# Low part of the second weight's blocks: subtraction on VectorE in place of GpSimd

**Profiler page.** One profiled execution on the slowest core, in us unless ns is written; L12 is line 12 of the kernel. 1 busy time (PEld: TensorE's weight loads), 2 busy tenths in 40 slices (PEclk: granted clock), 3 DMA queues, 4 the chain that ended last, 5 costly groups with the idle time before them and its releaser, 6 DMA issues. The chain is left out here.

```text
span 1887.7 us, 20427 instructions
## 1 busy us (share of the span) xinstructions
PE 1713.5 (91%) x7500; PEld 1377.1 (73%) x7500; DVE 1144.1 (61%) x1403; ACT 725.9 (38%) x1163; POOL 877.1 (46%) x633
## 2 busy tenths in 40 slices
PE   4679999988999998999966899999799999899995
PEld 2568888876777776888655788888677777678884
DVE  4973343339889899216398533433589898981134
ACT  4454343433434334213535543434234334341133
POOL 2464675533444458123225646755344444752222
PEclk9889999999999998999987999999999999999997
DMA  6216333364423000311223443333922310001112
GB/s 239 90 57 222 109 114 109 115 256 167 156 79 123 1 0 23 113 55 45 91 117 127 165 158 96 121 98 105 375 98 90 134 68 1 1 23 45 45 45 89
DMA packets 79058, 196.59 MB, mean 104 GB/s; under 512 B 6640, under 2 KB 6768, under 8 KB 78960
## 3 DMA queue, kind: packets, MB, share of 16 engines
q1 hardware_dynamic: 78432, 195.30, 29.5%
q10 hardware_dynamic: 528, 0.00, 0.0%
HBM read 144.94 MB, written 50.33 MB: 103 GB/s over the span
## 5 line engine op out<-in xcount | busy, mean ns | idle before, releaser
L493 POOL TENSOR_TENSOR wr_l<-wq,wr_h 128x512 fp32r<-128x512 f32 x224 | 314.8, 1406 | 337.5 <-ACT wr_h L642 337.5
L486 POOL TENSOR_TENSOR wr_l<-raw,wr_h 128x512 fp32r<-128x512 f32 x224 | 307.1, 1375 | 284.9 <-ACT wr_h L628 284.8
L1039 DVE TENSOR_TENSOR hr_l<-hq,hr_h 128x512 fp32r<-128x512 f32 x224 | 261.0, 1171 | 78.1 <-ACT hr_h L656 78.0
L642 ACT ACTIVATE wr_h<-wq 128x512 fp32r<-128x512 f32 x224 | 141.5, 632 | 380.0 <-PE A L1318 188.9
L628 ACT ACTIVATE wr_h<-raw 128x512 fp32r<-128x512 f32 x224 | 141.0, 631 | 327.1 <-PE C L1318 131.3
L1316 PE MATMUL A<-wr_h,hr_h 128*128 128x512 f32 x448 | 181.2, 405 | 33.9 <-DVE hr_l L1039 28.4
L1316 PE MATMUL C<-wr_h,hr_h 128*128 128x512 f32 x448 | 180.6, 403 | 23.7 <-DVE hr_l L1039 17.2
L504 POOL TENSOR_TENSOR w_lo<-raw,w_hi 128x1024 fp32r<-128x1024 f32 x32 | 77.8, 2430 | 258.6 <-ACT w_hi L676 258.6
L1316 PE MATMUL A<-act_h,wr_h 128*128 128x512 f32 x448 | 177.6, 396 | 18.7 <-ACT upart L779 13.4
L1316 PE MATMUL C<-act_h,wr_h 128*128 128x512 f32 x448 | 177.5, 396 | 14.8 <-POOL wr_l L486 14.8
L1318 PE MATMUL A<-wr_h,hr_l 128*128 128x512 f32 x448 | 178.3, 398 | 0.0
(11 more groups left out here) (168 smaller groups left out, 3112.6 us busy)
## 6 DMA issues: line engine op xcount, KB each, us to landing
raw<-slabs SPq DMA_DIRECT2D x96, 512.0 KB, 4.1
hidden<-stage SPq DMA_DIRECT2D x128, 256.0 KB, 2.7
wq<-w SPq DMA_DIRECT2D x32, 1024.0 KB, 5.9
hq<-hidden SPq DMA_DIRECT2D x32, 1024.0 KB, 8.4
accp<-x SPq DMA_DIRECT2D x16, 512.0 KB, 13.6
x_mid<-accp SPq DMA_DIRECT2D x16, 512.0 KB, 4.9
acc<-x_mid SPq DMA_DIRECT2D x16, 512.0 KB, 8.5
out<-xz SPq DMA_DIRECT2D x16, 512.0 KB, 3.1
```

Source lines behind the costliest of these rows:

```text
L486: nc.gpsimd.tensor_tensor(wr_l[:, ring1(u), :], quad1(q, W_FROM[p]), wr_h[:, ring1(u), :].bitcast(F32), ALU.subtract).then_inc(sem["w1l_re ...
L493: nc.gpsimd.tensor_tensor(wr_l[:, ring2(u), :], wq[c % 2][W_FROM[ph]][:, p, :], wr_h[:, ring2(u), :].bitcast(F32), ALU.subtract).then_inc( ...
L642: nc.scalar.activation(wr_h[:, ring2(u), :], wq[c % 2][W_FROM[ph]][:, p, :], ACT.Copy)\
L1039: nc.vector.tensor_tensor(hr_l[:, ring2(u), :], hq[c % 2][H_FROM[ph]][:, p, :], hr_h[:, ring2(u), :].bitcast(F32), ALU.subtract).then_inc( ...
```

**Starting point.**

- Median of three runs: 1888.66 us (1887.6 to 1890.35)
- Profiled execution, its time: 1889.57 us
- Profiled execution, its span: 1887.7 us
- TensorE matmuls, busy: 1713.5 us (91%)
- VectorE, busy: 1144.1 us (61%)
- ScalarE, busy: 725.9 us (38%)
- GpSimd, busy: 877.1 us (46%)
- wr_l of W2 on GpSimd (L493): x224, 314.8 us, mean 1406 ns
- hr_l on VectorE (L1039): x224, 261.0 us, mean 1171 ns

**Computes.**

```python
fn = _ln(ssm_out, g_ffn, b_ffn).reshape(b, s, d * d)        # 2 x 1024 x 1024
h = jax.nn.gelu(fn @ W1 + bb1, approximate=False)           # W1: 1024 x 4096
y = (h @ W2 + bb2).reshape(b, s, d, d)                      # W2: 4096 x 1024
return ssm_out + y
```

**Patch.** The function low2 of GpSimd, which makes wr_l for the second layer, is gone with its two calls. VectorE's low2, which makes hr_l, now first waits for wr_h, makes wr_l with the same operands, and then goes on to hr_l. The semaphores and their counts stay.

```diff
@@ GpSimd @@
-            def low2(b, u):
-
-                c, ph, p = u // (PRODUCTS * CP4), u // CP4 % PRODUCTS, u % CP4
-                pool.wait_ge(sem["w2h_ready"], UNITS * b + u + 1)
-                nc.gpsimd.tensor_tensor(wr_l[:, ring2(u), :], wq[c % 2][W_FROM[ph]][:, p, :],
-                                        wr_h[:, ring2(u), :].bitcast(F32), ALU.subtract).then_inc(sem["w2l_ready"], 1)
-
...
-                    elif s + 2 - UNITS < 2:
-                        low2(b, s + 2 - UNITS)
...
-                    if s + 2 < UNITS:
-                        low2(b, s + 2)
@@ VectorE @@
                 def low2(u):
 
                     c, ph, p = u // (PRODUCTS * CP4), u // CP4 % PRODUCTS, u % CP4
+                    dve.wait_ge(sem["w2h_ready"], UNITS * b + u + 1)
+                    nc.vector.tensor_tensor(wr_l[:, ring2(u), :], wq[c % 2][W_FROM[ph]][:, p, :],
+                                            wr_h[:, ring2(u), :].bitcast(F32), ALU.subtract).then_inc(sem["w2l_ready"], 1)
                     dve.wait_ge(sem["h2h_ready"], UNITS * b + u + 1)
                     nc.vector.tensor_tensor(hr_l[:, ring2(u), :], hq[c % 2][H_FROM[ph]][:, p, :],
                                             hr_h[:, ring2(u), :].bitcast(F32), ALU.subtract).then_inc(sem["h2l_ready"], 1)
```

**Forecast.** The prediction took TensorE, at 2.71 us per second-layer unit, as the limit, with VectorE nearly as loaded. Removing about 2 us of TensorE waiting in each of eight chunks, about 16 us, gave 1873 us, range 1861 to 1886.

**Effect.** Change in run time: -1.7%.

The kernel takes 1856.72 us (1855.98 to 1858.02, four runs) in place of 1888.84 us (four runs of the kernel before): the ratio is 0.9829, with a 95% interval of 0.9813 to 0.9845. The profiled execution spans 1854.4 us against 1887.7.

A forecast was written before the change was run, and what follows sets the result against it.

The forecast's parts named there:

- a VectorE operation costs 0.6 us and a collision 0.7 to 1.1 us: Second dense layer: each unit's added VectorE subtraction costs 0.6 us and removes about one collision of 0.7 to 1.1 us.
- VectorE's five operations for a heavy unit fit in about 3.0 us: Units of later chunks' P1, P2 and P7: five VectorE operations at 0.60 us take 3.0 us, against 3.5 us before.
- about 2 us of TensorE waiting in each of eight chunks: Second dense layer: the change removes about 2 us of TensorE waiting per chunk, about 16 us, from the listed 45.6 us.
- waits at the stage's start hang on transfers and stay: Start of the second-layer stage: part of TensorE's 45.6 us of waits hangs on transfers and is not removed; no separate size.
- The strongest way to be slower: Heavy second-layer units: VectorE needs 0.68 us per operation, 3 us more lost per chunk, ending at 1912 us; slower: chance 0.09.

**Why the direction was right and the size wrong.**

**The main cause.** The kernel went from 1888.84 to 1856.72 us because GpSimd's subtraction had kept VectorE standing in the second dense layer, where VectorE sets TensorE's pace, and the 0.6 us operation that VectorE got for it is cheaper than the standstill. The layer's second product runs per batch in four chunks; a chunk is seven products, in the order P1, P6, P2, P7, P5, P4, P3, of four units each, and a unit is twelve matmuls. VectorE sets the pace in the heavy products P1, P2 and P7, where each unit also asks it for sums of quadrants. The windows view of P7 and P4 of a middle chunk before the change (PE, PEld, DVE, ACT, POOL; clock; DMA):

```profile
623.39:636.61 13.22, 11.95 (x48) 8.69 (x49) 13.08 (x17) 4.46 (x8) 6.04 (x4) 1.00 0.00 0
647.58:658.46 10.88, 10.88 (x49) 9.01 (x48) 9.28 (x13) 4.62 (x8) 5.18 (x4) 1.00 0.01 2
```

In P7 VectorE was busy 13.08 of 13.22 us, and TensorE, which needs 10.88, waited; in P4 VectorE had room. After the change P7 took 11.82 us and P4 still 10.88. Three runs show the cause. With an idle GpSimd subtraction per unit put back into the kernel after the change, on a tile that nobody reads, it took 1935.49 us. With GpSimd's subtraction of the kernel before cut to 64 of 512 columns, and no VectorE operation added, it took 1831.48 us. With GpSimd's additions of the last chunk cut to 64 columns in the kernel after, it took 1835.83 us. So of 58 us that the collisions with the subtraction cost, the added operation takes 26 back, 18 of them in the two last chunks beside those additions, and 32 remain.

**That a VectorE operation costs 0.6 us and a collision 0.7 to 1.1 us was right.** After the change the low parts start 0.60 us apart, and VectorE's older subtraction, for the low part hr_l of the hidden values, fell from 1171 to 734 ns on average. In each middle chunk before the change 25 VectorE operations were stretched, by about 18.6 us in all, 0.74 us each; the 28 added ones cost 16.8 us at 0.60 us each. The Trainium skill, "SBUF — State Buffer", section "Who interferes with whom", says that a VectorE instruction with two SBUF inputs contends with a GpSimd instruction that reads SBUF, and that one with at most one SBUF input, outside the modes that use both ports, does not; the same page's "Summary: rules for kernel authors" says that the second one to issue fully blocks until the first finishes. The traces agree: 0.68 us became 1.36 and 1.77 us beside the subtraction before the change, and two sums with one operand in PSUM took 1.27 to 1.28 us beside GpSimd and without it.

**That VectorE's five operations for a heavy unit fit in about 3.0 us was nearly right.** It was 3.13 us on average in P7, against TensorE's 2.72. Work done ahead, in the tiles' ring of three places, took up the difference but for 0.9 us per middle chunk.

**The step that failed is the term "about 2 us of TensorE waiting in each of eight chunks", 16 us in all.** It was mis-sized: the four middle chunks gave 4.0 us each, the two first ones 5.3 and 5.0, the two last ones 2.1 and 3.2, together 31.5 us. The prediction gives no working for the 2 us. Beside them stand a window's busy time, 18.36 of 20 us, and a list of waits that names 45.6 us of waiting for hr_l in the whole run, 5.7 per chunk, so that it left 3.7 of each standing; in the middle chunks only 0.9 us was left. The losses themselves were also larger than it read them, 93 us in the two batches, for neither view holds all of the loss. The windows view of one whole middle chunk, before the change and then after it (PE, PEld, DVE, ACT, POOL; clock; DMA):

```profile
588.23:669.34 81.11, 78.45 (x337) 62.36 (x336) 73.37 (x89) 32.32 (x56) 38.61 (x28) 1.00 0.05 19
```

```profile
578.93:656.03 77.10, 76.43 (x338) 62.98 (x336) 71.27 (x117) 32.33 (x56) 0.00 (x0) 1.00 0.05 20
```

By busy time TensorE lost 81.11 less 78.45, 2.7 us, but the chunk was 4.9 us longer than the 76.16 us that its 336 matmuls took where nothing held them up. A matmul of 0.39 us is followed by the next after 0.23 us, so that each gap hides about 0.16 us, and a gap shorter than that is not seen at all. The list of waits names 2.0 us of waiting for VectorE in this chunk. The starts show the rest (timeline of TensorE before the change, a short stop):

```profile
593.22 0.39 PE L1317 MATMUL A<-wr_l,hr_h 128*128 128x512 f32 x1
593.45 0.39 PE L1318 MATMUL A<-wr_h,hr_l 128*128 128x512 f32 x1
593.95 0.47 PE L1316 MATMUL A<-wr_h,hr_h 128*128 128x512 f32 x1
594.26 0.40 PE L1317 MATMUL A<-wr_l,hr_h 128*128 128x512 f32 x1
```

From 593.45 to 593.95 and on to 594.26 us there are 0.81 us where 0.45 would do, and no idle time is listed. The Trainium skill, "Perfetto Trace Analysis", section "Identifying the Most-Contended Engine", says that the matmul busy share is not a good measure of how close a kernel is to roofline, since pipelined instructions look smaller in the trace, and names two in its place, the share of peak arithmetic and the busy share of the weight loads. Here the latter was 76.9% before (62.36 of 81.11), 81.7% after and 82.8% where TensorE never waited (63.06 of 76.16): by it 7% of the chunk was lost before, where 6% were (4.9 of 81.11 us) and the matmuls' busy share shows 3%.

The same rows show that VectorE's total is no measure of the gain either: its busy time in the chunk fell by 2.1 us (73.37 to 71.27), and TensorE gained 4.0. The standstill left the heavy products, where TensorE waited for it, while part of the added work fell into products where VectorE had room.

**A second, smaller miss: that waits at the stage's start hang on transfers and stay.** That holds for the first product: P1 of the first chunk lost 9.1 us before and 8.7 after in the first batch, and ScalarE waits there for one transfer of hidden values, 8.1 us before and 7.8 after. P6, P2 and P7 behind it lost 11.2 us before and 6.4 after. With GpSimd's subtraction cut to 64 columns P2 and P7 lost nothing, and P6 still 3.8 us (5.3 in the second batch); what holds that rest of P6 was not tried.

**The strongest way to be slower** that the prediction named, that VectorE would need the whole 0.68 us for each operation and the kernel end at 1912 us, did not come: undisturbed operations overlap, and start 0.60 us apart, 0.71 us where one needs the result of the one before.

**What the prediction did not price** is the last chunk, where GpSimd's twelve additions of a shared sum per batch stay. They now run for 20.20 us without a pause, and each VectorE operation beside them takes 1.6 to 1.8 us, the new one too. So P2 and P7 of that chunk lose 12.2 us per batch after the change, as much as before (12.2 and 13.3), and the run with short additions got about 22 us from there.

**What to carry to other kernels.**

An operation moved from GpSimd to a nearly full VectorE can lighten VectorE, if the two read SBUF at the same time: compare the operation's own undisturbed spacing with the stretch that it puts on its neighbours, and expect little where other GpSimd work stays beside it: the last chunks gave 2.1 and 3.2 us, the middle ones 4.0 each. Look at the stretches where TensorE waits for VectorE, not at VectorE's total. Size the gain from the starts of the matmuls that open and close a stretch, against the same matmuls in a stretch without waits, and not from TensorE's busy share, which here showed 2.7 of 4.9 us.

**What the runs showed of the hardware that was not expected.**

By the profile's spans, which are rough for GpSimd, a GpSimd subtraction of 128x512 took 1.04 us undisturbed with one tile for both operands (float32 out), and 1.29 us with two tiles (fp32r out); which of the two differences counts was not tried. The standstill goes both ways: a GpSimd operation that started 0.05 us after a VectorE one took 1.55 us in place of 1.04. VectorE operations on SBUF tiles started 0.60 us apart, but 0.71 us apart where the second waited for the first one's result.
